# Full expert tiles of three batches run while the last batch is routed, and shared work goes behind the experts

## The chip, the cores and the metric

The kernel runs on 1 core of a Trainium2 chip, in float32. PE (TensorE) multiplies matrices, DVE (VectorE), ACT (ScalarE) and POOL (GpSimd) work on vectors, SP (SyncE) issues DMAs. Each engine runs its own instructions in order and waits on semaphores. The metric is the device time of one execution in microseconds.

## The reference

One transformer block with adaptive layer norm, for 4 batches of 512 tokens with 256 channels. The expert part, cut to what matters:

```python
x = x + ga * attention(layernorm(x) * (1 + ca) + sa)      # 16 heads of 16
h = layernorm(x) * (1 + cb) + sb
w, idx = top_k(softmax(h @ gate_w.T), 4)                  # 4 of 32 experts, w normalised
shared = sigmoid(h @ seg.T) * ((silu(h @ sg.T) * (h @ su.T)) @ sd.T)   # 512 wide
routed = sum_k w[k] * (silu(h @ g[idx[k]].T) * (h @ u[idx[k]].T)) @ dn[idx[k]].T   # 96 wide
x = x + gb * (shared + routed)
```

Every token is computed with its four experts and no others.

## The kernel before

**Attention.** `turns` holds one turn per batch. A turn has 32 places; at each, `between` lets every engine do small pieces beside the attention (tables FIRST, MIDDLE and LAST say which). In the turn of batch b the previous batch b-1 is normed (ACT, `second_norm`), turned to columns (PE, HT0 and HT1), given logits (LOG) and routed: DVE takes the top four, counts the tokens per expert, PE makes each token's rank (RANK), DVE turns rank and expert into a slot and makes the weights. The last turn, of batch 3, routes batch 2.

**Dispatch.** For each batch POOL scatters the token rows into `dispatched`, an array in HBM with a region per expert: `dispatch` issues 16 indirect DMAs (L515), four rounds k over four row tiles j; a round waits for the one before on its semaphore `disp[j]`, since the row's tail is overwritten. At its end it waits for all.

**Finish.** Behind the turns, `finish` runs the shared expert of batches 0 to 2 and two groups of batch 3. A group is one PSUM bank: SG (gate) and SU (up) are two matmuls of 512 columns (L949), SD (down) eight of 256 (L943); each takes its place on PE in a written list, and between them stand the output projection, norm and routing of batch 3 (`Finish.CHAIN`). SP loads the expert weights `up_sb` (two parts of 3 MB) and `down_sb` (3 MB) when the last value matmuls (`pv_done`) and the scatters of batch 2 are done (L411 to L417). DVE then makes a table of 96 tiles: expert and first row of each 128 rows.

**Experts.** 48 pairs of tiles: SP loads a pair's rows (`load_pair`, L430), PE turns them to columns (L1064), DVE copies them out, PE multiplies with `up_sb` (L1078), ACT and DVE make the gated product (`hid_s`), PE turns it (L1089) and multiplies with `down_sb` (L1099), ACT copies, POOL scatters the result rows into `results` (L535). The first 8 pairs are written out, the other 40 run as five loop iterations. A load waits for the result eight pairs back.

**Combine.** Behind the experts PE does the rest of batch 3's shared expert, SP gathers `results` in 16 loads, PE sums the four results of even row tiles (L1150), DVE those of odd ones (L1596), POOL adds them to x, ACT stores.

## Time and profile before

| | us |
|---|---|
| median of 3 runs (606.14 to 609.76) | 609.23 |
| profiled execution | 609.15 |
| its span | 607.4 |
| PE busy | 565.0 (93%) |
| DVE, ACT, POOL busy | 372.9, 255.6, 218.1 |

The span goes from the first to the last instruction of the profiled execution. PE is busy for 93% of it, so the question for any change is in which stretches PE stands, and what it waits for there; averages of the other engines tell little.

### The profile page before, as it was taken

To read this page: it belongs to the slowest core of one execution; us is meant where nothing else is said; L and a number is where in the kernel's file an instruction comes from. 1 tells how busy PE (TensorE), PEld (TensorE's weight loads), DVE (VectorE), ACT (ScalarE), POOL (GpSimd) and SP (SyncE) were. 2 spreads that over 40 slices of the span, in tenths; PEclk is the share of its full clock that TensorE was granted. 3 is DMA by queue.
4 is the path that set the end of the run, shared out by engine and by line. 5 is a ranking of instruction groups with operands and counts; after the bars stand their busy time and mean duration, and the time that the engine had idled before them with its cause. 6 is when DMAs were issued, how large, how long until landed. Compare 5 with 4: busy or idle time off the path is not lost.

```text
span 607.4 us, 10740 instructions
## 1 busy us (share of the span) xinstructions
PE 565.0 (93%) x3118; PEld 314.4 (52%) x3119; DVE 372.9 (61%) x860; ACT 255.6 (42%) x519; POOL 218.1 (36%) x284
## 2 busy tenths in 40 slices
PE   4889999999999999999999998998998999999881
PEld 3453233333333334334342564668897898987560
DVE  6385667777588776798763579435443444443683
ACT  3114545655766557554677130022343343443000
POOL 6100000000201833027233853531675666667332
PEclk9977999999999999999999999998999999999996
DMA  6242125100401314012000279524554555540691
GB/s 225 44 129 96 36 83 160 30 17 4 114 12 34 108 50 109 17 38 89 35 2 28 86 278 315 146 87 115 155 157 142 175 155 158 163 122 17 260 372 60
DMA packets 42343, 67.18 MB, mean 111 GB/s; under 512 B 9291, under 2 KB 32212, under 8 KB 41948
## 3 DMA queue, kind: packets, MB, share of 16 engines
q1 hardware_dynamic: 30208, 45.62, 25.3%
q0 software_dynamic: 7680, 16.87, 8.1%
q10 hardware_dynamic: 4416, 4.20, 2.1%
q8 instruction: 21, 0.34, 0.2%
q14 instruction: 18, 0.15, 0.1%
HBM read 38.93 MB, written 27.51 MB: 109 GB/s over the span
## 4 chain that ended last, share of the span: by engine, by line
PE 76%; DVE 9%; issue 4%; POOL 3%; DMA 3%; SPq 2%; ACT 1%; DVEq 0%; POOLq 0%; ACTq 0%
PE ps L852 22%; PE ps L865 10%; PE ps L1078 9%; PE ps L1099 6%; PE ps L801 4%; PE ps L949 4%; PE ps L943 3%; PE ps L1064 3%; PE ps L823 3%; PE ps L810 3%; DVE max_q L1190 2%; POOL dispatched L515 2%; PE ps L878 2%; PE ps L1089 2%; PE ps L787 1%
## 5 line engine op out<-in xcount | busy, mean ns | idle before, releaser
L1190 DVE TENSOR_REDUCE max_q<-ps 128x1 f32<-128x512 f32 x256 | 163.8, 685 | 73.6 <-PE ps L823 71.9
L680 ACT ACTIVATE probs<-ps 128x512 f32<-128x512 f32 x256 | 138.2, 595 | 98.9 <-PE ps L852 98.4
L823 PE MATMUL ps<-k_rows,q_rows 31*128 31x512 f32 x512 | 149.1, 673 | 1.9 <-DMA k_rows<-qk_raw 1.9
L852 PE MATMUL ps<-q_rows,k_rows 32*128 32x512 f32 x512 | 147.5, 646 | 1.1 <-DVE max_q L1190 0.9
L535 POOL DMA_INDIRECT results<-y_sb,dest x96 | 94.5, 984 | 68.1 <-issue 35.7
L852 PEld LDWEIGHTS ps<-q_rows,k_rows 32*128 32x128 f32 x512 | 43.2, 186 | 72.3 <-ACT probs L680 52.9
L1078 PE MATMUL ps<-up_sb,oT 128*128 x384 | 72.2, 332 | 2.5 <-DVE oT L1553 1.9
L865 PE MATMUL ps<-probs,v_ext 128*32 128x512 f32 x512 | 68.2, 605 | 1.1 <-ACT probs L680 1.1
L1078 PEld LDWEIGHTS ps<-up_sb,oT 128*128 128x128 f32 x384 | 62.5, 193 | 3.5 <-issue 3.3
L1099 PE MATMUL ps<-down_sb,e_hidT 96*128 x192 | 49.8, 382 | 3.8 <-ACT e_hidT L737 3.8
L1553 DVE COPY oT<-ps 128x512 f32<-128x512 f32 x48 | 33.1, 691 | 30.3 <-PE ps L1064 29.7
L488 POOL TENSOR_TENSOR rstd<-veps,mhalf 128x4 f32<-128x4 f32 x4 | 4.1, 1036 | 130.8 <-DVE veps L1272 129.0
L823 PEld LDWEIGHTS ps<-k_rows,q_rows 31*128 31x128 f32 x512 | 45.6, 191 | 10.3 <-DVE max_q L1190 3.9
L1560 DVE CAST dest<-xe 128x2 int32<-128x2 f32 x48 | 14.9, 310 | 51.0 <-ACT e_silu L720 51.0
L720 ACT ACTIVATE e_silu<-ps 128x192 f32<-128x192 f32 x48 | 15.9, 331 | 66.3 <-PE ps L1078 66.3
L729 ACT ACTIVATE y_sb<-ps 128x512 f32<-128x512 f32 x48 | 28.7, 597 | 29.2 <-PE ps L1099 28.6
L1099 PEld LDWEIGHTS ps<-down_sb,e_hidT 96*128 96x128 f32 x192 | 32.7, 190 | 7.8 <-issue 5.1
L634 ACT ACTIVATE sh_tanh<-ps 128x512 f32<-128x512 f32 x16 | 9.6, 597 | 63.5 <-PE ps L949 53.0
L865 PEld LDWEIGHTS ps<-probs,v_ext 128*32 128x32 f32 x512 | 10.1, 108 | 49.9 <-issue 31.1
L515 POOL DMA_INDIRECT dispatched<-h_even,slot_i x32 | 31.6, 986 | 9.5 <-POOL h_even L514 9.5
L515 POOL DMA_INDIRECT dispatched<-h_odd,slot_i x32 | 31.3, 978 | 9.1 <-POOL h_odd L514 9.1
L1064 PE MATMUL ps<-ident,xe 128*128 128x128 f32 x192 | 29.2, 275 | 0.7 <-DMA xe<-dispatched 0.7
(180 smaller groups left out, 697.4 us busy)
## 6 DMA issues: line engine op xcount, KB each, us to landing
xe<-dispatched SPq DMA_DIRECT2D x96, 129.0 KB, 2.1
up_sb<-results SPq DMA_DIRECT2D x16, 512.0 KB, 8.1
up_sb<-in_up SPq DMA_DIRECT2D x2, 3072.0 KB, 14.1
dispatched<-pad_rows SPq DMA_DIRECT2D x33, 129.0 KB, 4.1
down_sb<-in_down SPq DMA_DIRECT2D x1, 3072.0 KB, 30.6
x<-in_x ACTq DMA_DIRECT2D x4, 512.0 KB, 4.6
q_rows<-qk_raw SPq DMA_DIRECT2D x64, 32.0 KB, 1.9
k_rows<-qk_raw SPq DMA_DIRECT2D x64, 32.0 KB, 2.0
```

The lines of the kernel that those rows point to most:

```text
L515: pool.indirect_dma_start(out=xs, out_offset=bass.IndirectOffsetOnAxis(ap=slot_i[:, TOPK * j + k:TOPK * j + k + 1], axis=0), in_=h2[p % 2] ...
L535: pool.indirect_dma_start(out=yk, out_offset=bass.IndirectOffsetOnAxis(ap=dest[:, n:n + 1], axis=0), in_=y_sb[:, n % (2 * YP), :], in_offs ...
L680: act.activation(probs[:, u % 8, :], ps[:, st_bank(t.b, g, u), :], ACT.Exp).then_inc(exp_done, 1)
L729: act.activation(y_sb[:, y_at:y_at + 2, :].rearrange("p h d -> p (h d)"), ps[:, 6 + r % 2, :], ACT.Copy).then_inc(y_done, 1)
L823: pe.matmul(ps[:, banks[u % len(banks)], :], q_rows[32 * i:32 * i + ONE, b % 2, g, qt * P:(qt + 1) * P], k_rows[32 * i:32 * i + ONE, b % 2 ...
L852: pe.matmul(ps[:, st_bank(b, g, n), :], k_rows[32 * i:32 * i + 32, b % 2, g, kt * P:(kt + 1) * P], q_rows[32 * i:32 * i + 32, b % 2, g, :] ...
L865: mm = pe.matmul(ps[32 * i:32 * i + 32, O, :], v_ext[:, b % 2, kt, head(g, i), :], probs[:, (4 * kt + i) % 8, :], start=(kt == 0), stop=(k ...
L1064: mm = pe.transpose(ps[:, r % 2, (2 * half + k) * P:(2 * half + k + 1) * P], xe[:, 2 * r + half, k * P:(k + 1) * P], ident[:, :])
L1078: mm = pe.matmul(ps[:, 2 + r % 2, 2 * DM * half:2 * DM * (half + 1)], xeT[:, r % 2, (2 * half + k) * P:(2 * half + k + 1) * P], up_sb[:, b ...
L1099: mm = pe.matmul(ps[:, 6 + r % 2, half * D:(half + 1) * D], e_hidT[:, r % 2, half * P:(half + 1) * P], down_sb[:, bass.ds(es[half] * D, D) ...
L1190: dve.tensor_reduce(max_q[:, g % 2, qt, i:i + 1], ps[:, banks[(16 * g + n) % len(banks)], :], AXX, ALU.max).then_inc(max_done, 1)
L1553: dve.tensor_copy(xeT[:, r % 2, :], ps[:, r % 2, :]).then_inc(t_done, 1)
```

## The change

The amount of matmuls stays; their order and the waits change.

- The last turn takes the steps of batch 2's route at earlier places and makes a first table in it: from the counts of batches 0 to 2, 16 tiles that are certain to be full.
- `q`, `k` and `v` are split by even and odd batch, so SP loads the first half of `up_sb` in the last turn. The other half and `down_sb` follow when the last value matmuls are done; `h2_even` has moved, and this load no longer waits for batch 2's scatters.
- `finish` keeps the shared expert of batch 0 alone (FRONT), with batch 3's projection, norm and logits. The 8 pairs of the 16 tiles follow, then batch 1's shared expert (BEHIND), then the loop with the other 40 pairs. In the first pairs ACT copies the columns, and one bank holds the turned products and one the results, since other banks serve the routing.
- DVE makes batch 3's weights, slots and the second table between the first pairs' products. POOL scatters two pairs' results, then batch 3's rows, then the other results.
- The buffer for tile rows holds 4 pairs instead of 8; a load waits for the product four pairs back (`hid_s`).
- The shared expert of batches 2 and 3 goes behind the experts (Late), between the sums. From batch 1 on the gate takes ACT's Silu instead of Tanh.

SP's queue at the weight loads, behind the last turn's rows of maxima; first the kernel before, then the change. `disp0` to `disp3` count landed scatters.

```order
L354 DMA q_rows<-neg_max 4x128 [waits misc1_free]
L354 DMA q_rows<-neg_max 4x128 x3
L415 DMA up_sb<-in_up 128x6144 [waits disp2,disp1,disp3,disp0,pv_done]
L415 DMA up_sb<-in_up 128x6144
L417 DMA down_sb<-in_down 96x8192
L429 TENSOR_LOAD tab [waits disp2,disp1,disp3,disp0,misc5_free,tab_s,pad_s]
```

```order
L387 DMA q_odd<-neg_max 4x128 [waits misc1_free]
L387 DMA q_odd<-neg_max 4x128 x3
L446 DMA up_sb<-in_up 128x6144 [waits pv_done]
L449 DMA up_sb<-in_up 128x6144 [waits pv_done]
L450 DMA down_sb<-in_down 96x8192
L455 TENSOR_LOAD tab [waits disp3,disp2,misc5_free,disp1,oT_s,disp0,tab_s]
```

The waits for the scatters have moved from the weights to the first tile rows.

POOL at the end of batch 2's scatters (`rstd` is the deviation of batch 3's norm), before and now:

```order
L515 DMA dispatched<-h_even,slot_i 69760x258 [waits pool_s]
L488 TENSOR_TENSOR rstd<-veps,mhalf 128x4 [waits stats2]
L514 COPY h_even<-tails 128x2 [waits disp0,pow_s]
L515 DMA dispatched<-h_even,slot_i 69760x258 [waits pool_s]
L514 COPY h_even<-tails 128x2 [waits disp1]
```

```order
L555 COPY h_even<-tails 128x2 [waits disp3]
L556 DMA dispatched<-h_even,slot_i 69760x258 [waits pool_s]
L529 TENSOR_TENSOR rstd<-veps,mhalf 128x4 [waits disp3,disp2,stats2,disp1,disp0]
L541 TENSOR_TENSOR h_odd<-h_odd,mod_b 128x2x256 [waits misc1_full,misc0_full,pow_s]
L542 TENSOR_TENSOR h_odd<-h_odd,mod_b 128x2x256 [waits pool_s]
```

The deviation stood between the third and the fourth round; it now stands behind the fourth and its landings.

PE from the last value matmuls, before and now (L787 and L848 turn batch 3's normed rows, L908 and L969 are its logits):

```order
L865 MATMUL ps<-probs,v_ext 32x512 x8
L949 MATMUL ps<-h2T,sgate_sb 128x512 x4
L878 MATMUL ps<-wo_g,oT 128x256 x8
L949 MATMUL ps<-h2T,sup_sb 128x512 x4
L949 MATMUL ps<-h2T,sgate_sb 128x512 x2
L949 MATMUL ps<-h2T,sup_sb 128x512 x2
L949 MATMUL ps<-h2T,sgate_sb 128x512 x2
L787 MATMUL ps<-ident,h_odd 128x128 x8
L949 MATMUL ps<-h2T,sup_sb 128x512 x2
L908 MATMUL ps<-gate_sb,h2T_late 128x33 x8
L949 MATMUL ps<-h2T,sgate_sb 128x512 x4
L943 MATMUL ps<-sdown_sb,sh_hidT 128x256 x8
```

```order
L926 MATMUL ps<-probs,v_odd 32x512 x8
L1010 MATMUL ps<-h2T,sgate_sb 128x512 x4
L939 MATMUL ps<-wo_g,oT 128x256 x8
L1010 MATMUL ps<-h2T,sup_sb 128x512 x4
L1010 MATMUL ps<-h2T,sgate_sb 128x512 x2
L1010 MATMUL ps<-h2T,sup_sb 128x512 x2
L1010 MATMUL ps<-h2T,sgate_sb 128x512 x2
L1010 MATMUL ps<-h2T,sup_sb 128x512 x2
L848 MATMUL ps<-ident,h_odd 128x128 x8
L1004 MATMUL ps<-sdown_sb,sh_hidT 128x256 x8
L969 MATMUL ps<-gate_sb,h2T_late 128x33 x8
L1004 MATMUL ps<-sdown_sb,sh_hidT 128x256 x8
```

One more group stands ahead of the transposes. Behind the logits, 24 groups of shared work followed before (and the ranks and the table); now one, and then the first tiles.

The diff, cut to its core:

```diff
+XN = 4
+FIRST_TILES = 16
+FIRST_PAIRS = FIRST_TILES // 2
...
-    LAST = {"MAX0": 0, "WO0": 3, "WO1": 5, "MAX1": 8, "HT0": 14, "HT1": 15, "MAX2": 16, "LOG": 17, "RANK": 25}
+    LAST = {"MAX0": 0, "WO0": 3, "WO1": 5, "MAX1": 8, "HT0": 12, "HT1": 13, "LOG": 15, "MAX2": 16, "RANK": 20, "CNT": 20, "TAB": 26}
+    WHEN = {"NORM": (10, 11, 12, 13), "TOP": 18, "EXPERTS": 19, "SHIFT": 20, "EXPS": 21, "ONE": 21, "CHOICE": 22, "BEFORE": 23,
+            "WEIGHTS": 25, "RANKED": 26, "SLOTS": 27, "ENDED": 28}
+    WHEN_LAST = {"NORM": (10, 10, 11, 11), "TOP": 16, "EXPERTS": 16, "SHIFT": 16, "EXPS": 17, "ONE": 17, "CHOICE": 17, "BEFORE": 18,
+                 "WEIGHTS": 19, "RANKED": 20, "SLOTS": 20, "ENDED": 21, "TABLE": 22, "PACK": 27}
...
-    CHAIN = {1: ("WO0", "WO1"), 6: ("HT0", "HT1"), 7: ("LOG",), 10: ("RANK", "CNT"), 15: ("TAB",)}
+    CHAIN = {"WO0": 0, "WO1": 1, "HT0": 0, "HT1": 1, "LOG": 1, "RANK": 6, "CNT": 1, "TAB": 6}
+    FRONT = {"SG0@0": 2, "SG1@0": 3, "SU0@0": 4, "SU1@0": 5, "SG2@0": 2, "SU2@0": 3, "SG3@0": 4, "SU3@0": 5, "SD0@0": 4, "SD1@0": 5}
+    BEHIND = {"SG0@1": 3, "SG1@1": 4, "SU0@1": 6, "SU1@1": 1, "SG2@1": 3, "SU2@1": 4, "SG3@1": 6, "SU3@1": 1, "SD0@1": 3, "SD1@1": 4}
...
-    BANKS = (4, 5, 0, 1)
+    BANKS = (4, 5, 7, 6)
...
+        self.shared = []
+        for s in (B - 2, B - 1):
+            self.shared += [f"SG0@{s}", f"SG1@{s}", f"SU0@{s}", f"SU1@{s}", f"SG2@{s}", f"SU2@{s}", f"SG3@{s}", f"SU3@{s}",
...
+    def part(self, n):
+        cuts = (0, 9, 10, 13, 16, 18, 19, 20)
+        return self.shared[cuts[n]:cuts[n + 1]] if n + 1 < len(cuts) else []
...
                 turn(t)
+                if t is last:
+                    sp.wait_ge(pv_done, 4 * NG * (B - 1))
+                    sp.dma_start(up_sb[:, 0:E * 2 * DM], up[0:P, :]).then_inc(up_ld, 16)
 
             sp.wait_ge(pv_done, 4 * NG * B)
+            sp.dma_start(up_sb[:, E * 2 * DM:2 * E * 2 * DM], up[P:2 * P, :]).then_inc(up_ld, 16)
+            sp.dma_start(down_sb[:, :], down).then_inc(up_ld, 16)
+            def load_pair(q, r):
+                for half in range(2):
+                    at = sp.value_load(tab[0:1, bass.ds(P + 2 * q + half, 1)], min_val=0, max_val=E * CAP)
+                    sp.dma_start(xe[:, 2 * (r % XN) + half, :], xs[bass.ds(at, P), :]).then_inc(xe_ld[r], 16)
+            sp.wait_ge(tab_s, 1)
...
             for j in range(TJ):
-                sp.wait_ge(disp[j], 16 * TOPK * (B - 1))
...
+                sp.wait_ge(disp[j], 16 * (B - 1) * TOPK)
...
+            written(sp, fin, "SU3@0")
+            sp.wait_ge(oT_s, KD * B)
+            for r in range(FIRST_PAIRS):
+                if r >= XN:
+                    sp.wait_ge(hid_s, r - XN + 1)
+                load_pair(r, r)
             sp.wait_ge(pad_s, 16 * (E + 1))
-            sp.wait_ge(tab_s, 1)
-
+            sp.wait_ge(tab_s, 2)
             for j in range(TJ):
                 sp.wait_ge(disp[j], 16 * B * TOPK)
...
             with sp.Fori(1, PAIRS // XP, 1) as i:
                 for r in range(XP):
 
-                    sp.wait_ge(y_out[r % YP], 32 * (XP // YP * (i - 1) + r // YP + 1))
+                    sp.wait_ge(hid_s, XP * i + r - XN + 1)
                     apart(sp)
                     load_pair(XP * i + r, r)
...
-                    if k == 2 and t is turns[B - 1]:
-                        deviations2(fin)
                 for j in range(TJ):
...
+            def results(q, r):
+                pool.wait_ge(y_done, q + 1)
+                apart(pool)
+                for half in range(2):
+                    n = 2 * r + half
+                    pool.indirect_dma_start(out=yk, out_offset=bass.IndirectOffsetOnAxis(
+                        ap=dest[:, n:n + 1], axis=0), in_=y_sb[:, n % (2 * YP), :], in_offset=None,
+                        bounds_check=NY - 1, oob_is_err=False).then_inc(y_out[r % YP], 16)
...
+            deviations2(fin)
             scale_and_shift(fin)
+            for r in range(2):
+                results(r, r)
             dispatch(fin)
-
-            with pool.Fori(0, PAIRS // XP, 1) as i:
+            for r in range(2, FIRST_PAIRS):
+                results(r, r)
+            with pool.Fori(1, PAIRS // XP, 1) as i:
                 for r in range(XP):
...
+                    results(XP * i + r, r)
...
+                if t >= 2 * TJ:
+                    pool.wait_ge(late_s, (t - 2 * TJ) // 2 + 1)
...
-                act.activation(sh_tanh[:, c % 2, :], src, ACT.Tanh, scale=0.5).then_inc(tanh_s, 1)
+                if s:
+                    frees(act.activation(sh_tanh[:, c % 2, :], src, ACT.Silu), t, name)
+                else:
+                    act.activation(sh_tanh[:, c % 2, :], src, ACT.Tanh, scale=0.5).then_inc(tanh_s, 1)
...
-            for r in range(XP):
+            def first_columns_out(q):
+                act.wait_ge(t_full, q + 1)
+                above(act, u_full, q - 1)
+                act.activation(xeT[:, q % 2, :], ps[:, q % 2, :], ACT.Copy).then_inc(t_done, 1)
+            for r in range(FIRST_PAIRS):
+                first_columns_out(r)
                 slot(0, r, r, r)
+            for c in range(4):
+                tanh_gate(1, c)
...
-            for c in (2, 3):
+            for c in range(4):
+                tanh_gate(B - 2, c)
+            for c in range(2):
                 tanh_gate(B - 1, c)
...
-                for n, name in enumerate(t.shared):
+                for name in t.FRONT:
                     shared(name)
-                    if n == 1:
+                    if name == "SG1@0":
                         for m in range(2):
                             project_o(t, m)
-                    if n == 6:
+                    if name == "SU3@0":
                         pe.wait_ge(h2_norm, TJ * t.b)
                         for k in range(KD):
                             rows_to_columns(t, f"HT{k}", h2[(t.b - 1) % 2], k)
-                    if n == 7:
+                    if name == "SD0@0":
                         logits(t)
-                    if n == 10:
-                        ranks(t)
...
-                above(pe, ht_done, q - 1)
+                if isinstance(q, int) and q < FIRST_PAIRS:
+                    above(pe, ht_done, q)
+                elif r == -2:
+                    pe.wait_ge(ht_done, q)
...
-            slots(0, range(XP), None, True)
+                    if begun is None and r == 2:
+                        ranks(fin)
+                        counts(fin)
+            slots(0, range(FIRST_PAIRS), None, True)
+            table(fin)
+            pe.wait_ge(t_done, FIRST_PAIRS)
+            pe.wait_ge(hid_s, FIRST_PAIRS - 1)
+            for name in fin.BEHIND:
+                shared(name)
+            pe.wait_ge(tab_s, 2)
             with pe.Fori(1, PAIRS // XP, 1) as i:
...
             pe.wait_ge(hid_s, PAIRS)
-            for name in late.shared[0:2]:
+            pe.wait_ge(ht_done, PAIRS)
+            pe.wait_ge(t_done, PAIRS)
+            for name in late.part(0):
                 shared(name)
-            pe.wait_ge(y_done, PAIRS)
-            for name in late.shared[2:6]:
-                shared(name)
-            pe.wait_ge(t_done, PAIRS)
             for n in range(NT // 2):
...
-                    shared(f"SD{n - 2}@{B - 1}")
                 pe.wait_ge(comb_ld[t % CR], 16 * (t // CR) + 16)
                 if n >= 2:
...
+                for name in late.part(n + 1):
+                    shared(name)
...
+            def first_table(t):
+                frees(dve.tensor_scalar(cnt[:, :], full(dve, t, "CNT")[:, 0:E], float(1 - P), None, ALU.add), t, "CNT")
...
+                over_thresholds(ntile[:, :], cnt[:, :])
+                st.then(dve.tensor_tensor_scan(ctile[:, :], ones[:, 0:E], ntile[:, :], 0.0, ALU.mult, ALU.add))
+                st.then(dve.tensor_scalar(ctile[:, :], ctile[:, :], float(FIRST_TILES), None, ALU.min))
...
-                for n, name in enumerate(t.shared):
-                    shared(name)
-                    if n == 1:
+                for name in t.FRONT:
+                    if name != "SD1@0":
+                        shared(name)
+                    if name == "SG1@0":
                         residual(t, 0)
                         statistics2(t, 0)
                         residual(t, 1)
                         statistics2(t, 1)
                         variances2(t)
+                    if name == "SU1@0":
                         minus_mean2(t)
-                    if n == 7:
-                        top_logits(t)
...
+                top_logits(t)
+                top_experts(t)
+                shifted_logits(t)
+                choices_of_one(t)
+                choices(t)
+                counts_before(t)
+                shared("SD1@0")
...
-            for r in range(XP):
-                columns_out(r, r)
-                if r:
-                    gated(r - 1, r - 1)
+            gated(0, 0)
+            weights(fin)
+            ranks_out(fin)
+            slots(fin)
+            slots_out(fin)
+            weights_end(fin)
+            gated(1, 1)
+            gated(2, 2)
+            other_tiles(fin)
+            gated(3, 3)
+            other_table(fin)
+            for r in range(4, FIRST_PAIRS - 1):
+                gated(r, r)
+            pack_table(fin)
+            for name in fin.BEHIND:
...
+                for name in late.part(n + 1):
+                    if name[1] == "D":
+                        dve.wait_ge(prod_s, 2 * n + 2)
+                    shared(name)
```

## Rows read from the trace of the kernel before

**Rows 1.** Busy time by stretch: us, busy per engine, PEclk, DMA share, GB/s.

```profile
411.00:437.00 26.00, 23.40 (x139) 21.80 (x140) 12.08 (x36) 8.12 (x21) 9.86 (x10) 0.93 0.46 132
...
458.00:557.00 99.00, 95.88 (x593) 86.91 (x592) 41.66 (x130) 40.13 (x101) 64.32 (x66) 1.00 0.48 140
...
557.00:571.00 14.00, 12.56 (x35) 6.26 (x34) 4.44 (x7) 2.38 (x4) 5.92 (x7) 1.00 0.30 103
...
584.00:608.00 24.00, 7.76 (x34) 5.91 (x32) 12.72 (x18) 0.00 (x0) 7.49 (x10) 0.78 0.41 155
```

**Rows 2.** Timeline from 556: start us, us, engine, line, operation, count [idle before].

```profile
557.65 3.60 PE L949 MATMUL ps<-h2T_late,sup_sb 128*128 128x512 f32 x8
...
569.56 1.97 PE L1150 MATMUL ps<-up_sb,ident 128*128 128x256 f32 x8 [1.44 <-DMA up_sb<-results]
...
573.86 3.62 PE L943 MATMUL ps<-sdown_sb,sh_hidT 128*128 128x256 f32 x16
...
594.86 1.89 DVE L1596 TENSOR_REDUCE gtmp<-up_sb 128x256 f32<-128x1024 f32 x1
```

**Rows 3.** Timeline of the last turn, and of batch 3's table on VectorE.

```profile
317.43 1.06 PE L865 MATMUL ps<-probs,v_ext 128*32 128x512 f32 x8
...
324.97 1.06 PE L865 MATMUL ps<-probs,v_ext 128*32 128x512 f32 x8
...
325.01 0.29 DVE L1341 TENSOR_TENSOR rank<-ps,base_f 128x128 f32<-128x128 f32 x1
...
327.57 0.18 DVE L1336 RECIPROCAL sg<-sgt 128x4 f32<-128x4 f32 x1
...
328.58 1.29 POOL L515 DMA_INDIRECT dispatched<-h_even,slot_i  x1 [0.52 <-POOL h_even L514]
...
333.00 3.70 PE L949 MATMUL ps<-h2T,sgate_sb 128*128 128x512 f32 x8
...
370.73 0.18 DVE L1365 COPY cnt<-ps 128x32 f32<-128x32 f32 x1
...
374.66 0.16 DVE L1388 SCALAR_TENSOR_TENSOR tcol<-tcol 128x1 f32<-128x1 f32 x1
```

**Rows 4.** Loads and scatters: timeline; landings of L415, L417, L515; queues from 371 to 383.

```profile
354.28 0.82 SPq L415 DMA_DIRECT2D up_sb<-in_up  x2
...
DMA to landing us min/median/max: 10.1/14.1/18.0
...
L417 SPq DMA_DIRECT2D down_sb<-in_down x1: 1326/1326/1326, 355.1 to 355.1; - x1
...
DMA to landing us min/median/max: 30.6/30.6/30.6
...
DMA to landing us min/median/max: 2.4/2.5/14.5
...
369.03 1.01 POOL L515 DMA_INDIRECT dispatched<-h_odd,slot_i  x1 [0.28 <-POOL h_odd L514]
...
383.60 0.18 POOL L514 COPY h_odd<-tails 128x2 f32<-128x2 f32 x1 [9.23 <-DMA dispatched<-h_odd,slot_i]
...
q1 hardware_dynamic: 88, 2.72, 95.9%
...
q0 software_dynamic: 50, 0.14, 5.5%
```

**Rows 5.** Timeline: batch 3's deviation on POOL and its transposes on PE.

```profile
345.74 1.05 POOL L488 TENSOR_TENSOR rstd<-veps,mhalf 128x4 f32<-128x4 f32 x1
...
350.49 1.09 PE L787 MATMUL ps<-ident,h_odd 128*128 128x128 f32 x8 [0.67 <-ACT h_odd L612]
```

**Rows 6.** The page's group of result scatters; chain of waits at the first loop end.

```profile
L535 POOL DMA_INDIRECT results<-y_sb,dest x96 | 94.5, 984 | 68.1 <-issue 35.7
...
450.60 0.07 SPq L434
...
456.51 0.65 PE ps L1064 x4
```

More of the change, by code:

```diff
@@ L88, in at, with now @@
         return name in self.places and self.places[name][-1] == place
+    def now(self, name, place):
+        return (self.WHEN_LAST if self.fill else self.WHEN).get(name) == place
     def halves(self, name, place):
@@ L281, in adaln_moe_kernel @@
         late = Late(B + 1, used)
+        last = turns[B - 1]
         PAIRS = MT // 2
@@ L665, in between @@
                 if t.post:
-                    if place in (10, 11, 12, 13):
-                        second_norm(t, [place - 10])
-                    if place == 17:
+                    norms = t.WHEN_LAST["NORM"] if t is last else t.WHEN["NORM"]
+                    if place in norms:
+                        second_norm(t, [j for j in range(TJ) if norms[j] == place])
+                    if t.at("LOG", place):
                         logits_out(t)
-                    if place == 21:
+                    if t.now("EXPS", place):
                         expert_weights(t)
@@ L984, in between @@
                     ranks(t)
+                if t.at("CNT", place):
+                    counts(t)
+                if t.at("TAB", place):
+                    table(t)
             def tokens_to_columns(t, name, n):
@@ L1096, in narrow @@
                 pe.wait_ge(ht_done, q + 1)
-                above(pe, y_done, q - 1)
+                if isinstance(q, int) and q < FIRST_PAIRS:
+                    if q == 0:
+                        front_done(6)
+                    above(pe, y_done, q)
+                else:
+                    if r == -3:
+                        behind_done(7)
+                    above(pe, y_done, q - 1)
                 for half in range(2):
-                    mm = pe.matmul(ps[:, 6 + r % 2, half * D:(half + 1) * D], e_hidT[:, r % 2, half * P:(half + 1) * P],
+                    mm = pe.matmul(ps[:, result_bank(q, r), half * D:(half + 1) * D], e_hidT[:, r % 2, half * P:(half + 1) * P],
                                    down_sb[:, bass.ds(es[half] * D, D)], start=True, stop=True)
@@ L1360, in slots_out, with over_thresholds @@
                 dve.tensor_copy(slot_i[:, :], slot_f[:, :]).then_inc(slots_s, 1)
-            def tile_table(t):
+            def over_thresholds(to, counts):
+                over = gtmp[:, :, :].rearrange("p a e -> p (a e)").rearrange("p (e r) -> p e r", r=NT)
+                st.then(dve.tensor_tensor(over, counts.unsqueeze(2).to_broadcast([P, E, NT]),
+                                          thr_f[:, :].unsqueeze(1).to_broadcast([P, E, NT]), ALU.is_gt))
+                st.then(dve.tensor_reduce(to, over, AXX, ALU.add))
@@ L1583, in gated_sum @@
                 dve.tensor_tensor(y_sb[:, t % CR, :], total, mod_b[:, (3 * b + 2) * D:(3 * b + 3) * D], ALU.mult).then_inc(prod_s, 1)
-            for name in late.shared[0:6]:
+            for name in late.part(0):
                 shared(name)
```

246 lines of the change are left out of this document (126 added, 120 removed).

## Prediction

> **What bounds the kernel now.** I read the busy time by stretch first. From 458 to 557, the expert loop, PE works 95.88 of 99 us at full clock [rows 1]; nothing but fewer matmuls shortens that part. Idle PE time stands at two ends: 2.6 us at the first tiles, 411 to 437, where the clock also falls to 0.93, and above all behind the experts, 1.4 us in 557 to 571 and 16.2 us in 584 to 608. The timeline of the end says why [rows 2]: PE leaves the experts at 557.65 (call this E), does the rest of batch 3's shared expert, meets the first gathered rows at 569.56, and then VectorE's reduces set the pace until the last one at 594.86, 12.5 us before the end. From E to the end there are 49.7 us. So the room is at the end, and the change sends matmuls there. The third place to look is where batch 2 is routed and the weights are loaded, since the change moves both.
>
> **What moves behind the experts.** Two shared groups of the gate or up kind took PE 3.60 us, one of the down kind 3.62 [rows 2]; each ends in a drain that a group right behind would cover, so I take 1.75 and 3.45. All of batch 2 (8 x 1.75 + 2 x 3.45 = 20.8) and two groups of batch 3 (3.5) leave the time before E: **-24.3 us**. Behind E there are then 16 x 1.75 + 4 x 3.45 = 41.8 of shared work and eight sums of 1.75. PE reaches the end of the last shared group after 41.8 + 6 x 1.75 + 0.9 (the first down group waits for VectorE's last product), rounded 52.6 us. The gathered rows come 11.9 us behind E [rows 2], inside the 18.3 us of the first nine groups, so they stall nothing. Silu for Tanh takes one product off VectorE in each gate group; PE sets the pace there, so I cost it at nothing. VectorE then still has that group's three operations (2.1), the reduce of tile 13 (1.9) and two products (1.1), then the reduce that starts 12.5 from the end: 17.7. E to the end: 52.6 + 17.7 = 70.3 instead of 49.7, **+20.6**. Moving the work is thus worth only 3.7 us: the last sums, adds and stores still come after the last shared group.
>
> **Batch 2's route and the weights.** Now the ranks are matmuls at place 20, behind the value matmuls of 317.43 [rows 3]: done at 319.2. From the rank add to the last weight VectorE takes 327.75 - 325.01 = 2.74, so the slots and weights stand at 322.0 and the first scatter goes at 322.9, 5.7 earlier than the 328.58 of now. Behind it VectorE makes the first table, 4.1 us by the one of now (370.73 to 374.82) [rows 3], to 326.1, and only then turns the heads that the value matmuls of 324.97 wait for. With that and the table's matmuls in the turn I add 2.0 (0 to 3): the finish starts at 335.0, not 333.00.
> Scatters follow each other by (345.74 - 328.58)/12 = 1.43 us [rows 3, 5]. The twelfth is issued at 338.6. But SyncE now sends the second half of the up weights and the down weights when the last value matmul is through, at 335.1; before, it waited for batch 2's scatters first (354.28, behind the last scatter) [rows 4]. The first half, sent in the last turn, is in before the scatters start.
> What a scatter does beside that load is in the trace. The first half of the up weights landed 10.1 us behind its issue, the second 18.0, the down weights 30.6: the last took 13.0 by itself [rows 4]. Batch 3's first scatter was issued into it at 369.03. Usually a scatter lands in 2.5 us; the slowest took 14.5, and POOL stood 9.23 us until 383.60, 2.1 before the load's end. Between 371 and 383 the scatter queue got 50 packets, 5.5% of the engines' time, the load 95.9% [rows 4].
> Now: load from 335.1, half of up 10.1, down 13.0 and the start 0.5, end about 358.7. Scatters 10 to 12 (335.8 to 338.6) are caught in it; scatter 16 waits for 12, so it goes at about 360.5 and lands at 363. Bounds: 346.9 with nothing caught (322.9 + 15 x 1.43 + 2.5), 366 if the three drain one after the other. I take 363, near the one row that shows this.
>
> **What waits for it.** POOL waits for all scatters of batch 2 before it takes batch 3's deviation; before, that stood between the third and the fourth round. From it to PE's transposes of batch 3 there are 350.49 - 345.74 = 4.75 us [rows 5]: 363.1 + 4.75 = 367.9. PE comes there at 335.0 + 17.5 (333.00 to 350.49) - 1.5 (its stalls there now) + 1.75 (one more group) = 352.7. In order as it is, it **stands 15.2 us**. The shared work that hid the routing is behind the experts now; what is left ahead of the transposes is 17.7 us long.
> After the transposes: 1.1, two down groups 6.9, the logits 1.7 (an estimate, half a down group), 1.0 for a product that waits behind the norm on ScalarE, and 2.0 for the clock: over 411 to 437, which begin with PE idle, it was granted at a mean of 0.93, so 1.8 of the 26 us went to it [rows 1], and the idle here is longer. First tiles from 380.6.
>
> **First tiles, and batch 3's route behind them.** Their matmuls are those of before. VectorE puts weights, slots and two table parts between them; the second tile pair waits about 2 us for 2.7 us of rank work, against 2.6 us and the clock loss lost at this place now: nothing, within 2 us. POOL's order is two results first, then 16 scatters. The second result is ready five pairs on, at 394.6; four scatters at 0.984 and 0.36 between [rows 6] end at 397; 16 x 1.43 + 1.5 gives the last landing at 421.5. From SyncE's release to PE's transposes the one exposed case took 456.51 - 450.60 = 5.9 [rows 6]: the loop starts at 427.4. PE itself is ready at 380.6 + 21.5 (eight pairs without their drain) + 21.7 (batch 1's shared expert with one wait) = 423.8, so it stands 3.6 us, and I add 1.5 for the clock.
> The loop: 557.65 - 456.51 = 101.1 for 32 pairs and the drain, 3.0 a pair; 40 pairs take 125.1. E is then 427.4 + 125.1 + 1.5 = 554.0, the end 624.3. Beside its span of 607.4 the profiled run took 609.15, 1.75 more: **626 us**, against 609.15 here and a median of 609.23, the same run for this purpose. Own range: 617 (scatters back by 355) to 633.
>
> **A rule that speaks the other way.** In those 12 us the scatter queue got 50 packets beside the load's 88 [rows 4], so it was neither shut out nor served at once. The Trainium skill, "DMA: Bandwidth & Descriptors", section "Queues, rings and completion order", says that each engine takes the rows of queues in turn and drains a whole packet, of some 9 to 17 descriptors, before it switches. By that rule the eight of a scatter's 128 rows that fall to an engine would pass behind one or two packets of the load, and the sum would be the first rival's 608; the trace agrees with the taking of turns, but not with a scatter being through so soon (14.5 us).
>
> **Rivals.** (1) Scatters pass the load. Then the deviation is taken at 348, PE doesn't stand at 352.7, first tiles start at 362.4, the loop 46.8 later at 409.2, E is 535.8 and the run 608. For it: the first scatters were issued before the load. Against: 9.23 us of POOL [rows 4]. 17%. (2) Faster: as (1), and batch 3's scatters land by 400 and not 403.6, so the loop follows PE at 405.8 without a clock loss: E 530.9, run 603, with no wait in the first pairs 601. The place is SyncE's release of the loop's loads, the price the 3.6 and 1.5 above, and it decides at the last scatter, for which POOL must come free 4 us sooner; its pace of 1.43 speaks against it. 10%. (3) Forecast, and the ring of four pairs also holds the loop: a load is now released by the product four pairs back. Four pairs last 12.0 us; from a release to the transposes the exposed case took 5.9 [rows 6], and a pair's own way from transposes to product spans two slots, 6.0: an estimate that leaves 0.1. If 0.6 is wanting in every four pairs, 40 pairs lose 6: 632. 11%. The forecast has 62%.
>
> **Numbers.** 1% (6 us) is what a measurement can tell. Faster by more: most of (2), 0.10. Within: (1) and a rest, 0.19. Slower: forecast and (3), 0.71. The range leaves out (2) and the top of (3): 606 to 633.
>
> **What would show it.** Right: in the trace after, POOL stands behind batch 2's scatters until the down weights land (near 359), PE stands some 15 us before eight transposes of h_odd near 353 to 368, the clock falls there, and the loop's first rows wait for batch 3's scatters; behind the experts some 70 us, PE busy for 52. Wrong: batch 2's last scatter landing near 347, or a loop pace away from 3.0 a pair.

## The result: slower by 2.4%

The changed kernel takes 621.92 us in the median of 10 runs (620.96 to 626.28), the kernel before 608.54 in 10 runs beside it (606.14 to 609.92): ratio 1.0242, 95% interval 1.0214 to 1.0269. The profiled execution took 621.08 with a span of 619.3, the one of before 609.15 with 607.4; all times below are in these spans unless a median is named.

First the busy time by stretch, as in [rows 1] (us, busy of PE, weight loads, DVE, ACT, POOL, then the granted clock, DMA share, GB/s):

```profile
351.60:366.50 14.90, 0.06 (x2) 0.02 (x1) 1.46 (x3) 2.14 (x5) 3.35 (x5) 0.67 0.46 121
...
366.50:370.00 3.50, 3.40 (x12) 2.73 (x13) 1.38 (x2) 1.97 (x3) 1.29 (x2) 0.50 0.00 0
...
437.00:549.30 112.30, 108.77 (x676) 99.08 (x675) 48.25 (x150) 46.34 (x116) 73.70 (x77) 1.00 0.49 148
...
549.30:600.00 50.70, 49.92 (x168) 31.67 (x168) 23.86 (x33) 5.37 (x9) 13.04 (x16) 1.00 0.54 192
...
600.00:619.00 19.00, 5.65 (x27) 4.64 (x25) 8.25 (x12) 0.00 (x0) 4.40 (x6) 0.75 0.12 42
```

For 14.9 us, from 351.6 on, PE does nothing, and in the 3.5 us behind it the granted clock is 0.50, the 1.2 GHz level. The loop (437 to 549) is as busy as in [rows 1]. Behind the experts PE is now busy for 49.92 of 50.70 us, and only the last 19 us are still VectorE's and the stores'.

POOL and SyncE where batch 2 is scattered (start us, us, engine, line, operation, idle before it and what ended that):

```profile
323.07 1.06 POOL L556 DMA_INDIRECT dispatched<-h_even,slot_i  x1 [0.29 <-POOL h_even L555]
...
334.32 0.34 SPq L449 DMA_DIRECT2D up_sb<-in_up  x1
...
339.09 0.96 POOL L556 DMA_INDIRECT dispatched<-h_even,slot_i  x1 [0.28 <-POOL h_even L555]
...
343.54 0.18 POOL L555 COPY h_even<-tails 128x2 f32<-128x2 f32 x1 [3.48 <-DMA dispatched<-h_even,slot_i]
...
354.45 0.18 POOL L555 COPY h_even<-tails 128x2 f32<-128x2 f32 x1 [5.88 <-DMA dispatched<-h_even,slot_i]
...
359.92 0.18 POOL L555 COPY h_even<-tails 128x2 f32<-128x2 f32 x1 [4.03 <-DMA dispatched<-h_even,slot_i]
...
363.08 1.05 POOL L529 TENSOR_TENSOR rstd<-veps,mhalf 128x4 f32<-128x4 f32 x1 [1.74 <-DMA dispatched<-h_even,slot_i]
```

The second half of the up weights is sent at 334.32, between the eighth and the ninth scatter. The twelfth scatter goes at 339.09, and from there POOL waits before each of the next ones. The chain of waits shows the piece that this puts on the path:

```profile
339.09 20.77 DMA dispatched<-h_even,slot_i
...
360.38 2.45 DMA dispatched<-h_even,slot_i
...
363.08 1.06 POOL rstd L529
```

20.77 us of one scatter's landing, and then 2.45 of the last one, before POOL takes the deviation at 363.08. How the loads and scatters landed (second half of up, down, all scatters from `h_odd` and `h_even`, min/median/max):

```profile
DMA to landing us min/median/max: 11.6/11.6/11.6
...
DMA to landing us min/median/max: 25.4/25.4/25.4
...
DMA to landing us min/median/max: 2.4/2.6/20.8
```

PE and POOL behind it, to the start of the loop:

```profile
334.19 3.70 PE L1010 MATMUL ps<-h2T,sgate_sb 128*128 128x512 f32 x8
...
366.49 1.97 PE L848 MATMUL ps<-ident,h_odd 128*128 128x128 f32 x8 [14.84 <-ACT h_odd L659]
...
368.55 4.62 PE L1004 MATMUL ps<-sdown_sb,sh_hidT 128*128 128x256 f32 x16
...
379.72 1.56 PE L1151 MATMUL ps<-up_sb,oT 128*128 x8 [0.44 <-ACT oT L800]
...
389.95 1.06 POOL L571 DMA_INDIRECT results<-y_sb,dest  x1 [16.49 <-ACT y_sb L777]
...
417.05 0.97 POOL L556 DMA_INDIRECT dispatched<-h_odd,slot_i  x1 [0.28 <-POOL h_odd L555]
...
424.11 0.65 PE L1136 MATMUL ps<-ident,xe 128*128 128x128 f32 x4 [1.53 <-DMA xe<-dispatched]
```

PE stands 14.84 us before the transposes of `h_odd`, which then take 1.97 us where they took 1.09 in [rows 5]. The last row is the loop's first: it waited 1.53 us for rows of the last scatter of batch 3.

Behind the experts (compare [rows 2]):

```profile
549.34 3.60 PE L1010 MATMUL ps<-h2T,sgate_sb 128*128 128x512 f32 x8
...
567.58 1.89 PE L1242 MATMUL ps<-up_sb,ident 128*128 128x256 f32 x8
...
598.58 3.62 PE L1004 MATMUL ps<-sdown_sb,sh_hidT 128*128 128x256 f32 x16
...
606.70 1.90 DVE L1730 TENSOR_REDUCE gtmp<-up_sb 128x256 f32<-128x1024 f32 x1
```

The experts end at 549.34 instead of 557.65, the first sum comes 18.2 us behind that, the last shared group runs at 598.58, and the last reduce begins at 606.70, 12.6 us before the end. From the experts' end to the end there are 70.0 us instead of 49.7. So 8.3 us were won ahead of this point and 20.2 lost behind it: the 11.9 by which the span grew. 24.3 us of matmuls left the part ahead of it; the stand and its clock took most of that back.

### The profile page after: what moved, and what is told of

It is laid out like the page before. It is cut to its first block, busy times and chain, and to the rows that moved or that the text cites. A ratio compares the mean times of both kernels' runs of the same rounds, so it can differ in the third digit from the quotient of the medians.

```text
span 619.3 us, 10757 instructions
## 1 busy us (share of the span) xinstructions
PE 566.0 (91%) x3124; PEld 315.3 (51%) x3125; DVE 360.8 (58%) x863; ACT 260.0 (42%) x527; POOL 217.0 (35%) x286
## 4 chain that ended last, share of the span: by engine, by line
PE 77%; POOL 6%; DVE 5%; DMA 5%; issue 3%; ACT 1%; SPq 1%; POOLq 0%; DVEq 0%; ACTq 0%
PE ps L913 21%; PE ps L926 9%; PE ps L1151 9%; PE ps L1186 6%; PE ps L1010 4%; PE ps L862 4%; POOL dispatched L556 4%; DMA dispatched<-h_even,slot_i 4%; PE ps L1004 4%; PE ps L1136 3%; PE ps L884 3%; PE ps L871 3%; DVE max_q L1285 2%; PE ps L939 2%; PE ps L1169 2%
## 5 line engine op out<-in xcount | busy, mean ns | idle before, releaser
L884 PE MATMUL ps<-k_even,q_even 31*128 31x512 f32 x256 | 75.7, 712 | 1.3 <-DMA k_even<-qk_raw 1.3
L913 PE MATMUL ps<-q_even,k_even 32*128 32x512 f32 x256 | 75.8, 652 | 0.9 <-DVE max_q L1285 0.9
L884 PE MATMUL ps<-k_odd,q_odd 31*128 31x512 f32 x256 | 73.5, 639 | 0.0
L1151 PE MATMUL ps<-up_sb,oT 128*128 x384 | 70.7, 328 | 1.0 <-issue 0.6
L913 PE MATMUL ps<-q_odd,k_odd 32*128 32x512 f32 x256 | 71.4, 637 | 0.0
L1679 DVE COPY oT<-ps 128x512 f32<-128x512 f32 x40 | 27.7, 692 | 27.9 <-PE ps L1136 27.4
L913 PEld LDWEIGHTS ps<-q_even,k_even 32*128 32x128 f32 x256 | 21.1, 187 | 38.0 <-ACT probs L731 27.7
L913 PEld LDWEIGHTS ps<-q_odd,k_odd 32*128 32x128 f32 x256 | 21.6, 183 | 32.8 <-ACT probs L731 23.5
L926 PE MATMUL ps<-probs,v_odd 128*32 128x512 f32 x256 | 34.1, 604 | 1.8 <-ACT probs L731 1.8
L926 PE MATMUL ps<-probs,v_even 128*32 128x512 f32 x256 | 34.1, 605 | 0.0
## 6 DMA issues: line engine op xcount, KB each, us to landing
down_sb<-in_down SPq DMA_DIRECT2D x1, 3072.0 KB, 25.4
```

The source lines that it names most:

```text
L884: pe.matmul(ps[:, banks[u % len(banks)], :], q_rows[b % 2][32 * i:32 * i + ONE, g, qt * P:(qt + 1) * P], k_rows[b % 2][32 * i:32 * i + ONE ...
L913: pe.matmul(ps[:, st_bank(b, g, n), :], k_rows[b % 2][32 * i:32 * i + 32, g, kt * P:(kt + 1) * P], q_rows[b % 2][32 * i:32 * i + 32, g, :] ...
L926: mm = pe.matmul(ps[32 * i:32 * i + 32, O, :], v_ext[b % 2][:, kt, head(g, i), :], probs[:, (4 * kt + i) % 8, :], start=(kt == 0), stop=(k ...
L1151: mm = pe.matmul(ps[:, 2 + r % 2, 2 * DM * half:2 * DM * (half + 1)], xeT[:, r % 2, (2 * half + k) * P:(2 * half + k + 1) * P], up_sb[:, b ...
L1679: dve.tensor_copy(xeT[:, r % 2, :], ps[:, r % 2, :]).then_inc(t_done, 1)
```

## The experiments

All stand on the changed kernel. Ratios are to runs of the kernel before on the same chip. Some profiles have 1 to 2 us more in the attention stage (there batch 2's first scatter goes at 324.6 to 325.9 and not 323.1), so a point of time is compared with the first scatter or the load of its own profile.

| run | the edit | median us | ratio (95%) |
|---|---|---|---|
| changed kernel | | 621.92 | 1.0242 (1.0214 to 1.0269) |
| e1_pieces8 | loads in 8 pieces | 615.6 | 1.0116 (1.0089 to 1.0144) |
| e2_deviation_early | deviation before scatter 14 | 616.13 | 1.0126 (1.0095 to 1.0158) |
| e3_load_waits | load behind batch 2's scatters | 617.94 | 1.0169 (1.0139 to 1.0199) |
| e4_pieces2 | loads in 2 pieces | 620.37 | 1.0209 (1.0179 to 1.0238) |
| e5_both | 8 pieces, early deviation | 606.64 | 0.9978 (0.9958 to 0.9998) |
| e6_filled | e5, two groups ahead of the loop | 602.45 | 0.9906 (0.9877 to 0.9935) |
| e7_batch2_ahead | batch 2's shared work ahead of the loop | 623.13 | 1.0245 (1.0219 to 1.0271) |
| e8_filled_pieces4 | e6 with 4 pieces | 603.43 | 0.9920 (0.9897 to 0.9944) |
| e9_filled_whole | e6 with whole loads | 612.68 | 1.0082 (1.0059 to 1.0105) |

**Is it the load?** e3 gives it back its old wait.

```diff
             sp.wait_ge(pv_done, 4 * NG * B)
+            for j in range(TJ):
+                sp.wait_ge(disp[j], 16 * TOPK * (B - 1))
             sp.dma_start(up_sb[:, E * 2 * DM:2 * E * 2 * DM], ...)
```

> The weight load waits for all of batch 2's scatters, as it did in the kernel before. Theory: the scatters land at 2.5 us each, the last near 347.5, PE does not stand at batch 3's transposes; but the load then goes from 347.5 and its down weights land 25.4 us on, near 373, so PE stands some 9 us before the first tiles. Run 615, 613 to 618. Rival (something else than the load slows the scatters): the last landing stays near 363, and the first tiles come later than now, over 625.

Its timeline: the load's issue, the deviation, the first rows on PE.

```profile
347.27 0.34 SPq L451 DMA_DIRECT2D up_sb<-in_up  x1
...
347.45 1.05 POOL L531 TENSOR_TENSOR rstd<-veps,mhalf 128x4 f32<-128x4 f32 x1 [1.75 <-DMA dispatched<-h_even,slot_i]
...
373.32 2.17 PE L1138 MATMUL ps<-ident,xe 128*128 128x128 f32 x8 [11.45 <-DMA xe<-dispatched]
```

Without the load a scatter lands in 2.4 to 2.8 us (two of the first ones, still in the attention stage, took 4.2 and 3.1), the deviation is taken at 347.45 and PE doesn't stand at the transposes. The load then starts at 347.27, its down weights land 24.8 us behind their issue, and PE stands 11.45 us at the first rows instead. The mechanism is as expected; the run came out at 617.94, the upper edge: the stand was 2.5 us longer than forecast, and behind it the first eight transposes took 2.17 us, at a low clock again. So the load does slow the scatters, and putting it back behind them only moves the stand.

**What in the load?** e1 cuts the second half of up and the down weights by columns into eight DMAs each, e4 into two; the bytes stay, the row that one descriptor moves gets shorter.

```diff
-            sp.dma_start(up_sb[:, E * 2 * DM:2 * E * 2 * DM], up[P:2 * P, :]).then_inc(up_ld, 16)
-            sp.dma_start(down_sb[:, :], down).then_inc(up_ld, 16)
+            U, V = E * 2 * DM // 8, E * D // 8
+            for c in range(8):
+                sp.dma_start(up_sb[:, E * 2 * DM + c * U:E * 2 * DM + (c + 1) * U],
+                             up[P:2 * P, c * U:(c + 1) * U]).then_inc(up_ld, 16)
+            for c in range(8):
+                sp.dma_start(down_sb[:, c * V:(c + 1) * V], down[:, c * V:(c + 1) * V]).then_inc(up_ld, 16)
...
-            pe.wait_ge(up_ld, 48)
+            pe.wait_ge(up_ld, 272)
```

> Theory (the engines take turns between the scatter queue and the load queue, one packet each, and a packet of the load is one whole row of 24.6 or 32.8 KB): in eight pieces a row has 3.1 or 4.1 KB, so a scatter's turns come eight times as fast. The twelfth scatter of batch 2 lands within 4 us of its issue (20.8 in the changed kernel), the sixteenth near 348, the deviation of batch 3 is taken near 348 instead of 363.08, PE stands at most 2 us before batch 3's transposes (14.84 there now) and keeps its clock. Run 607, 605 to 610. Rival (the load has precedence by bytes, or the ring of scatters is slow for another reason): cutting changes nothing, 622.

> Second half of the up weights and the down weights in two pieces each, rows of 12.3 and 16.4 KB. Theory of turns by row: a scatter under the load takes half of the 5.4 us that it took on the mean of the changed kernel, 2.7; the sixteenth lands near 357.5 and not 362.8, PE's stand is 9 to 10 us and not 14.8. Run 617, 614 to 619, between the whole rows and the eight pieces. Rival (bytes ahead count, not rows): 622.

The timeline of e1: POOL's last scatter of batch 2, the deviation, PE's transposes:

```profile
347.95 0.96 POOL L559 DMA_INDIRECT dispatched<-h_even,slot_i  x1 [0.28 <-POOL h_even L558]
...
355.37 1.04 POOL L532 TENSOR_TENSOR rstd<-veps,mhalf 128x4 f32<-128x4 f32 x1 [6.46 <-DMA dispatched<-h_even,slot_i]
...
358.78 1.97 PE L851 MATMUL ps<-ident,h_odd 128*128 128x128 f32 x8 [5.59 <-ACT h_odd L662]
```

The timeline of e4, the same three:

```profile
350.97 0.96 POOL L559 DMA_INDIRECT dispatched<-h_even,slot_i  x1 [0.28 <-POOL h_even L558]
...
362.56 1.04 POOL L532 TENSOR_TENSOR rstd<-veps,mhalf 128x4 f32<-128x4 f32 x1 [10.63 <-DMA dispatched<-h_even,slot_i]
...
365.97 1.97 PE L851 MATMUL ps<-ident,h_odd 128*128 128x128 f32 x8 [12.44 <-ACT h_odd L662]
```

Time from issue to landing of batch 2's 9th, 11th, 12th, 13th and 16th scatter, and the mean step from one landing to the next under the load (from the 9th to the 12th where the loads are whole, else to the 16th):

| kernel | load rows KB | to landing us | step us |
|---|---|---|---|
| changed | 24.6, 32.8 | 8.7, 16.7, 20.8, 16.2, 2.4 | 5.5 |
| e4, 2 pieces | 12.3, 16.4 | 7.7, 8.0, 9.5, 9.6, 11.3 | 2.6 |
| e8, 4 pieces | 6.1, 8.2 | 7.7, 7.0, 6.6, 8.1, 8.7 | 2.1 |
| e1, 8 pieces | 3.1, 4.1 | 6.6, 6.0, 6.2, 6.7, 7.2 | 1.7 |
| e3, no load beside | | 2.5, 2.6, 2.5, 2.6, 2.5 | 1.4 |

Halving the rows halves the step, 5.5 to 2.6 (2.7 was forecast). The two means are over different scatters, but from the first landing behind 347 to the last in the load the step is halved too: 6.4 us in the changed kernel (347.1 to 359.9) and 3.0 in e4 (347.5 to 362.3). In e1 the last scatter lands at 355.1 while pieces of the down weights land until about 362, so the scatters wait for rows ahead of them, not for the load's bytes. (Shorter rows and more DMAs came together in these edits; more DMAs with whole rows were not run.) Down to POOL's own pace of issue, 1.43 us, there is then little left. But the time to landing doesn't fall below 6 us down to rows of 3.1 KB, and there e1 was forecast too well: its last scatter landed at 355.1 and not near 348, PE stood 5.59 us where at most 2 was expected, and the run was 615.6 and not 607. In e4 the pace is 2.6 and each scatter lies 8 to 12 us in the queue, so the last one still lands at 362.3 (with the load's issue 1.9 us later than in the changed kernel), PE stands 12.44 us, and the run, 620.37, gains a third of what was forecast: it lies outside the range and nearer to the rival's 622, and only the steps between landings speak against the rival there. Where a scatter beside small pieces spends its 6 us is read in the last section.

**Is it the deviation's place?** e2 takes it out from behind the landings.

```diff
                         if k:
                             pool.wait_ge(disp[j], 64 * p + 16 * k)
+                        if t is last and (k, j) == (3, 1):
+                            deviations2(fin)
...
-            deviations2(fin)
             scale_and_shift(fin)
```

> Theory (PE's stand comes only from POOL's order: deviation behind the landings of batch 2): with the deviation between scatter 13 and 14 it is taken near 345.5, PE does not stand at batch 3's transposes. The scatters stay as slow, the last lands near 364, so the first tile rows come then, and PE stands 4 to 6 us there instead. Run 611, 609 to 613. Rival (the logits or the first rows are late anyway because of the load): 617 or more.

Its timeline: the deviation, the last scatter, the first rows on PE.

```profile
349.38 1.04 POOL L529 TENSOR_TENSOR rstd<-veps,mhalf 128x4 f32<-128x4 f32 x1 [2.30 <-DMA dispatched<-h_even,slot_i]
...
362.76 1.11 POOL L558 DMA_INDIRECT dispatched<-h_even,slot_i  x1 [0.28 <-POOL h_even L557]
...
370.04 1.09 PE L1137 MATMUL ps<-ident,xe 128*128 128x128 f32 x4 [6.23 <-DMA xe<-dispatched]
```

The stand at the transposes is gone, and the rows show where it went: the last scatter is issued at 362.76 and lands at 365.4, and PE stands 6.23 us before the first rows of tiles. That is the forecast mechanism; the run, 616.13, is 5 us over the forecast 611. The deviation came 3.9 us later than forecast, since it still stood behind the wait for scatter 10. This profile has 1.9 us more ahead of the load's issue (336.20), PE's first tiles run at a low clock behind the stand (1.09 us for four transposes that take 0.60 in the changed kernel), and the second pair waits another 0.96.

**Both.** e5 has eight pieces and the deviation ahead of scatter 14, now also ahead of the wait for scatter 10.

```diff
                     for j in range(TJ):
+                        if t is last and (k, j) == (3, 1):
+                            deviations2(fin)
                         if k:
                             pool.wait_ge(disp[j], 64 * p + 16 * k)
```

> Eight pieces and the deviation ahead of scatter 14 together. In the eight pieces alone PE still stood 5.6 us at batch 3's transposes, since the last scatter landed at 355.1; with the deviation at about 346 this stand goes. The first rows then come at 358 to 359, the down weights near 360, and PE is there at about 364. Theory (scatters beside the load were the whole loss): first products 8 us earlier than with the pieces alone, run 607.5, 606 to 609, equal to the kernel before. Rival (something else of the first tiles stands next, the loads of rows or batch 3's route): 611 or more.

Its timeline: the deviation and PE's first rows.

```profile
346.39 1.05 POOL L532 TENSOR_TENSOR rstd<-veps,mhalf 128x4 f32<-128x4 f32 x1
...
364.85 0.63 PE L1140 MATMUL ps<-ident,xe 128*128 128x128 f32 x4 [0.20 <-DMA xe<-dispatched]
```

The deviation is taken at 346.39, PE's idle before the first rows is 0.20 us, and the run is 606.64: forecast met, and the loss of the change is gone. Alone the two edits gave 6.3 and 5.8 us, together 15.3: each alone leaves the other's wait as the last one.

**What is left at the loop.** e6 moves two gate groups of batch 2 back ahead of the loop, and the last down group one sum later.

```diff
-    BEHIND = {..., "SD0@1": 3, "SD1@1": 4}
+    BEHIND = {..., "SD0@1": 3, "SD1@1": 4, "SG0@2": 6, "SG1@2": 1}
...
+        self.shared = self.shared[2:]
...
-        cuts = (0, 9, 10, 13, 16, 18, 19, 20)
+        cuts = (0, 7, 8, 11, 14, 16, 17, 17, 18)
```

> As the one before, and two groups of batch 2's shared expert (gate 0 and 1) ahead of the loop instead of behind the experts, where PE stood 1.5 to 1.9 us for batch 3's scatters and lost some clock; and the last down group one sum later. Theory: 1.5 us of the stand and about 1 us of clock come back, and 1 us at the end: run 604.5, 602.5 to 607. Rival (the loop follows PE already): no gain or 1 us lost against the one before.

Its timeline: PE's first rows and those of the loop.

```profile
362.25 0.63 PE L1142 MATMUL ps<-ident,xe 128*128 128x128 f32 x4 [0.54 <-DMA xe<-dispatched]
...
409.74 0.60 PE L1142 MATMUL ps<-ident,xe 128*128 128x128 f32 x4
```

The loop's first transposes (409.74) now come without a wait; in e5 PE stood 1.02 us there. The run is 602.45, 0.9906 of the kernel before (0.9877 to 0.9935): **faster than both kernels**, by 0.9% and 3.1%. Its median is 4.2 us under e5's; of the profiles' difference, 604.9 - 599.5 = 5.4, 2.5 is already there at batch 2's first scatter (325.9 against 323.4), so some 3 us belong to the edit, near the 3 forecast. But of the forecast's parts the 1 us of clock wasn't there to win: from 400 to 420 e5's granted clock was 1.00. What the two parts of the edit brought each was not run apart.

**What the pieces are worth in it.** e8 has four pieces, e9 none.

```diff
-            U, V = E * 2 * DM // 8, E * D // 8
-            for c in range(8):
+            U, V = E * 2 * DM // 4, E * D // 4
+            for c in range(4):
```

> As e6_filled with four pieces of each load, rows of 6.1 and 8.2 KB. Three turns of a row a scatter: 1.4 us a scatter under the load (2.6 was measured with two pieces, 5.5 with whole rows), which is POOL's own pace of issue, so the last scatter lands near 357, as with eight pieces. Run 602.5, 601 to 605. A delay of 6 to 7.6 us stayed for each scatter with eight pieces; if it is the turns, four pieces make it longer (10 or more) and the last landing is later by 3, run 605; if it is a floor, it stays at 6 to 8.

> As e6_filled with the two loads whole. Theory: the scatters are as slow as in the changed kernel, the last lands near 364; the deviation is out of their way, so PE stands before the first rows, 6 to 7 us, and loses 2 of clock. Run 611, 609 to 613. Rival (the deviation's place and the filling were the gain, the pieces not): 605 or less.

The timeline of e9, the last scatter and the first rows:

```profile
361.25 0.96 POOL L560 DMA_INDIRECT dispatched<-h_even,slot_i  x1 [0.28 <-POOL h_even L559]
...
368.32 1.09 PE L1139 MATMUL ps<-ident,xe 128*128 128x128 f32 x4 [6.95 <-DMA xe<-dispatched]
```

With whole loads PE stands 6.95 us there and the run is 612.68, both as forecast. The pieces are worth 9 to 10 us once nothing else covers the wait. Four pieces give 603.43, whose interval overlaps that of eight; the time to landing is 6.6 to 8.7 us, at most some 1 us more than with eight and not the 10 that turns alone would give.

**Does work behind the experts cost?** e7 puts all of batch 2's shared expert ahead of the loop.

```diff
-    BEHIND = {..., "SD0@1": 3, "SD1@1": 4}
+    BEHIND = {..., "SD0@1": 3, "SD1@1": 4, "SG0@2": 6, "SG1@2": 1, "SU0@2": 3, "SU1@2": 4, "SG2@2": 6,
+              "SU2@2": 1, "SG3@2": 3, "SU3@2": 4, "SD0@2": 6, "SD1@2": 1}
...
-        for s in (B - 2, B - 1):
+        for s in (B - 1,):
...
-        cuts = (0, 9, 10, 13, 16, 18, 19, 20)
+        cuts = (0, 8, 8, 9, 10)
```

> The changed kernel with all of batch 2's shared expert ahead of the loop, behind batch 1's, and only batch 3's behind the experts. Theory: 20.8 us of matmuls ahead of the loop cover its stand of 1.5 and the clock, so the loop starts 19.3 later; the way from the experts' end to the end falls from 70.0 to 53.2 (49.7 of before and two more groups, 3.5). Sum +2.5: run 624, 622 to 626.5. Rival (work behind the experts is where the change loses): 619 or less.

Its timeline, the first shared group behind the experts:

```profile
570.53 3.60 PE L1007 MATMUL ps<-h2T_late,sgate_sb 128*128 128x512 f32 x8
```

The experts end here, 21.2 us later than in the changed kernel, and the end of the span is at 621.2, 50.7 behind that. Moving 20.8 us of matmuls behind the experts is worth 1.2 us in the median (623.13 against 621.92) and 1.9 in the spans. The two sides were forecast at +19.3 and -16.8, and were +21.2 (1.3 of it from a later start of the transposes) and -19.3; the sum, +2.5 forecast, is about right. In the ratios, 1.0242 and 1.0245, the two can't be told apart. So the move of shared work did neither harm nor much good.

## Why the prediction was right, step by step

The forecast was 626, the result 621.92, with the sign and the place as forecast, and the mechanism too, but for the way to the last landing. By terms:

| step | forecast | trace |
|---|---|---|
| batch 2's first scatter | 322.9 | 323.07 |
| finish starts | 335.0 | 334.19 |
| down weights landed | 358.7 | 360.1 |
| last scatter of batch 2 landed | 363 | 362.8 |
| PE comes to the transposes | 352.7 | 351.6 |
| PE stands | 15.2 | 14.84 |
| first products | 380.6 | 379.72 |
| loop starts | 427.4 | 424.11 |
| loop, 40 pairs | 125.1 | 125.2 |
| experts' end to the end | 70.3 | 70.0 |
| span | 624.3 | 619.3 |

**What waits** came out within 1.4 us at each step up to the first products. That the wait of VectorE's order (table, heads) adds 2 us to the turn was too much by 0.8. The clock: the transposes took 0.88 us more than before and the down group behind them 4.62 us, against 3.62 in [rows 2]; 1.9 us, where 2.0 was taken.

**Where 363 came from** is right in its end and not in its way. The forecast had three scatters caught until the load's end, 360.1. In fact they were served from 340 on, one every 5.5 us on the mean: the landings are 343.5, 354.3 and 359.9 for the 9th, 11th and 12th. The count of packets shows how (queue, packets, MB, share of the engines; 335.5 to 339.5, 340 to 346 and 346 to 350):

```profile
q1 hardware_dynamic: 51, 1.25, 84.9%
...
q1 hardware_dynamic: 96, 2.11, 94.5%
q0 software_dynamic: 96, 0.26, 11.7%
...
q1 hardware_dynamic: 30, 0.98, 100.3%
...
q0 software_dynamic: 28, 0.12, 13.7%
```

From 335.5 to 339.5 the scatter queue gets no packet, though the 9th was issued at 334.77. From 340 on there is one packet of the scatters for one of the load, and from 346 on a load packet has some 32 KB, a whole row of the down weights. With half rows it is again one for one, with packets of 11 KB (e4, 342 to 348):

```profile
q1 hardware_dynamic: 190, 2.05, 87.1%
q0 software_dynamic: 181, 0.51, 21.1%
```

The Trainium skill, "DMA: Bandwidth & Descriptors", section "Queues, rings and completion order", says that an engine takes turns between queues and drains a whole packet at each: these rows agree with the turns from 340 on (how its packet of some 9 to 17 descriptors stands to the profile's packets is not shown here). What was wrong is the price that the first rival was given by it. One scatter with no load beside it (e3, 334.6 to 335.6) reads

```profile
q0 software_dynamic: 48, 0.13, 37.0%
```

so a scatter has 48 packets, three an engine if they are spread evenly over 16, and 16 of the 48 have under 512 B. It then needs three turns, and each costs a whole row of the load: 11.6/8 = 1.45 us for up (128 rows on 16 engines), (25.4 + 0.4 - 11.6)/6 = 2.4 for down (96 rows). Three of these are 4.4 and 7.1 us, an estimate, around the 5.5 measured, and several scatters stand in the queue behind each other. So the rule of turns and the starving of the scatters don't exclude each other; the forecast weighed them as rivals.

That the 12th landed just at the load's end, as in the forecast, is luck: by this count the four scatters from the 9th to the 12th need 12 turns, and of the load's 8 + 6 = 14 rows an engine some 10 were left at 340 (66 packets had gone since 334). With rows half as long (e4) the 12th landed at 350.5, and the load went on until 362.

**Rivals.** (1) Scatters pass the load: no, 8.7 to 20.8 us. In e5, where the deviation no longer waits for the landings and the rows are short, the run is 606.64, near the 608 that this rival was priced at. (2) Faster: no; the first part of its condition, all of batch 2's scatters in by 347, holds in e3, and there the load itself is then late. (3) The ring of four pairs holds the loop: no, 125.2 us for 40 pairs.

**The sizes that were off.** The loop started 3.3 us earlier than forecast: batch 3's last scatter landed at 419.5 and not 421.5, since POOL's four result scatters ended at 394.97 and not 397, and the last scatter was issued at 417.05; and from SyncE's release to the transposes it took 4.6 us and not the 5.9 of [rows 6]. The 1.5 us put on for the clock at the loop were not lost, since PE stood 1.53 us there and not 3.6. With 0.3 of the tail, less 0.1 of the loop, that makes the 5.0 us between 624.3 and 619.3.

**Slips in the sum.** The tail's 52.6 is not what its terms give: 41.8 + 10.5 + 0.9 = 53.2, and the terms of the 17.7 add to 17.6, so the tail would have been 70.8, off by 0.8 and not by 0.3. The trace has 52.9 from the experts' end to the end of the last shared group and 17.1 from there. Batch 2's groups add to 20.9, not 20.8. And the first half of the up weights was not in before the scatters started: sent at 314.80, it landed 10.3 us later, 2 us behind the first scatter's issue, which still landed in 2.8 us.

## What to carry to other kernels

Here a large load that was released earlier took turns with the small transfers that ran beside it, and what waited for those was delayed by whole rows of the load. Before a load is moved, list the scatters and row loads in flight, who waits for them, and who stands behind that wait on the same engine. Short rows (the same bytes in four or eight DMAs) and taking an unrelated result out from behind the wait cost nothing that these times show; each alone won 6 us, both 15. Work moved to the end of a kernel is worth only the idle time that it fills there, here under 2 us for 21, while the cover that it gave in its old place can be worth more: where nothing covered the weights' landing (e3), PE stood 11.45 us before the first rows.
